# Scan kernel with a quantised FFN: FFN and weight products in single banks with a place each, group 1's softplus summed by TensorE, group 0's x1 normalised by ScalarE

## The edit

- `work_tiles()` builds the list of the two banks from the tables, so that each bank's product has a place of its own: the weights' twelve blocks, and the two halves of each gate and val product of group 0, can stand at different steps. The rounding of the weights is cut into halves (six of 1024 instead of three of 2048).
- Group 1's softplus: POOL's four operations and DVE's two go. ACT makes two more for each half (`softplus_rest`), PE sums the four terms as products with the identity into a bank `dl` (`softplus_sum`), DVE multiplies that bank by `u` (`delta_u`), and ACT copies it to `delta` (`delta_out`), which waits for DVE's.
- Group 0's x1 is normalised by ACT (`normalise_x1` at step 36) with a shift that POOL makes; DVE's step 35 now holds both the statistics and `ffn_input`.
- `scales` has two instructions instead of three, and tells ACT before DVE makes the output's scale.
- Nearly all places in the tables are chosen anew.

```diff
-PE_PROJ, ACT_U, ACT_PROJ, ACT_SPLIT = 10, 9, 14, (18, 20)
-PE_PRE, ACT_PRE = (15, 16), (17, 19)
-POOL_SOFTPLUS = (11, 12, 13, 14)
-DVE_SPLIT, DVE_DELTA = (13, 17), 27
+ACT_SPLIT = (18, 27)
+PE_PRE = (14, 18)
+ACT_MAG = (20, 21)
+ACT_LOG = (20, 24)
+ACT_REST = (20, 24)
+PE_SUMD = (21, 24)
+ACT_DELTA = (25, 28)
+DVE_SPLIT = (14, 22)
+DVE_DELTA = (23, 27)
...
-                link(nc.gpsimd.tensor_scalar(shift[:], mv[:, :, 0], -1.0, 1.0, ALU.mult, ALU.mult))
-                nc.gpsimd.tensor_tensor(shift[:], shift[:], nv[:, 1], ALU.mult).then_inc(s_rstd, 1)
+                v = shift[:, k, t0:t1]
+                link(nc.gpsimd.tensor_scalar(v, mv[:, t0:t1, 0], -1.0, 1.0, ALU.mult, ALU.mult))
+                nc.gpsimd.tensor_tensor(v, v, nv[:, 1, t0:t1], ALU.mult).then_inc(s_rstd, 1)
...
+            def softplus_rest(eh):
+
+                act.wait_ge(s_expln, 2 * (EH + eh) + 1)
+                link(nc.scalar.activation(du[:, 1, eh], mag[:, eh], ACT.Copy, bias=1.0))
+                nc.scalar.activation(du[:, 1, eh], du[:, 1, eh], ACT.Copy, bias=1.0, scale=-1.0).then_inc(s_wneg, 1)
+
+            def delta_out(eh):
+
+                t = wait_full(act, f"dl{eh}")
+                act.wait_ge(s_du, EH + eh + 1)
+                release(nc.scalar.activation(delta[:, 1, eh], t[:], ACT.Copy), f"dl{eh}")
...
+            def normalise_x1():
+
+                act.wait_ge(s_rstd, 2)
+                for t in range(GT):
+                    nc.scalar.activation(hn[:, t], x1[:, t], ACT.Identity, bias=shift[:, 1, t:t + 1],
+                                         scale=nv[:, 1, t:t + 1]).then_inc(s_hn, 1)
...
-            def deltas_rest():
-
-                dve.wait_ge(s_soft, len(POOL_SOFTPLUS))
-                link(nc.vector.tensor_tensor(delta[:, 1], du[:, 1], lnw[:], ALU.add))
-                nc.vector.tensor_tensor(du[:, 1], delta[:, 1], u[:, 1], ALU.mult).then_inc(s_du, EH)
+            def delta_u(eh):
+
+                t = wait_full(dve, f"dl{eh}")
+                nc.vector.tensor_tensor(du[:, 1, eh], t[:], u[:, 1, eh], ALU.mult).then_inc(s_du, 1)
...
+            def scales(row, src, t0, t1, done):
+
+                link(nc.vector.tensor_scalar(gam[:, src, t0:t1], gam[:, src, t0:t1], FLOOR, 1.0 / QMAX, ALU.max, ALU.mult))
+                nc.vector.reciprocal(gam[:, row, t0:t1], gam[:, src, t0:t1]).then_inc(done, 1)
...
-                dve.wait_ge(s_rstd, step + 1)
-                normalise(hn, x1, t0, t1, s_hn)
+                if g:
+                    dve.wait_ge(s_rstd, step + 1)
+                    normalise(hn, x1, t0, t1, s_hn)
...
+            def softplus_sum(eh):
+
+                name = f"dl{eh}"
+                t = work_tile(name)
+                pe.wait_ge(s_wneg, eh + 1)
+                for j, src in enumerate((mag[:, eh], du[:, 1, eh], lnw[:, eh], pre[:, eh])):
+                    last = nc.tensor.matmul(t[:], lhsT=ident[:], rhs=src, start=j == 0, stop=j == 3)
+                fill(last, name)
```

More of the change, by code:

```diff
@@ L104, in work_tiles @@
     first = ["inp", "ctx0", "conv0", "xin", "xproj", "dtw", "xc00", "conv1", "proj0", "pre00", "pre01", "ctx1"]
-    scans = ["xc10", "xc11", "proj1", "wsum", "pre10", "pre11", "z0", "z1"]
-    scans += [f"w{m}{k}" for m in "gvo" for k in range(4)]
     def tile(g, t, *kinds):
@@ L111, in tile @@
         return sum((names[kind] for kind in kinds), [])
-    scans += ["q00", "q01", "acol00"] + tile(0, 0, "gate") + tile(0, 1, "gate")
-    scans += tile(0, 0, "val") + tile(0, 1, "val") + tile(0, 0, "turn", "out") + ["z2", "z3"]
-    scans += tile(0, 2, "gate") + tile(0, 3, "gate") + tile(0, 1, "turn", "out")
-    scans += tile(0, 2, "val") + tile(0, 3, "val") + tile(0, 2, "turn", "out")
+    scans = []
+    for i in range(PE_OUT[-1] + 1):
+        if i % TAPS == 0 and i < EH * TAPS:
+            scans += [f"xc1{i // TAPS}"]
+        scans += [f"z{k}" for k in range(BG) if PE_Z[k] == i]
+        scans += ["proj1"] * (i == PE_PROJ) + ["wsum"] * (i == PE_WSUM)
+        scans += [f"pre1{eh}" for eh in range(EH) if PE_PRE[eh] == i]
+        scans += [f"dl{eh}" for eh in range(EH) if PE_SUMD[eh] == i]
+        scans += [f"w{'gvo'[k // 4]}{k % 4}" for k in range(12) if PE_ROWS[k] == i]
+        scans += ["q00", "q01", "acol00"] * (i == PE_COLS)
+        for t in range(GT - 1):
+            scans += tile(0, t, "turn") if PE_TURN[t] == i else []
+        for t in range(GT - 1):
+            scans += tile(0, t, "out") if PE_OUT[t] == i else []
+        scans += ["z2", "z3"] * (i == PE_ZLATE)
+        scans += [f"gate0{k // CH}{k % CH}" for k in range(CH * GT) if PE_GATE[k] == i]
+        scans += [f"val0{k // CH}{k % CH}" for k in range(CH * GT) if PE_VAL[k] == i]
     last = ["q10"]
@@ L525, in ffn_scale_parts @@
                 for m in range(2):
[L526 removed]
+                    last = nc.gpsimd.tensor_scalar(gam[:, 2 + m, ts], gam[:, 0, ts], wgam[:, m:m + 1], 1.0,
                                                    ALU.mult, ALU.mult)
@@ L565, in _ @@
                         skip_terms(1)
-                    if m in POOL_SOFTPLUS:
-                        softplus(POOL_SOFTPLUS.index(m))
                     if m == POOL_X1:
@@ L758, in _ @@
             projections(0)
-            softplus_parts(0, 0)
-            softplus_parts(0, 1)
+            for eh in range(EH):
+                magnitude(0, eh)
+                softplus_logs(0, eh)
             link(nc.scalar.activation(aneg[:], alog[:], ACT.Exp))
@@ L775, in _ @@
                     split_c(ACT_SPLIT.index(i))
-                if i in ACT_PRE:
-                    softplus_parts(1, ACT_PRE.index(i))
-                if i in ACT_ROUND:
-                    weight_round(ACT_ROUND.index(i))
-                if i in ACT_ROWS:
-                    for k in range(2):
-                        weight_rows(*divmod(2 * ACT_ROWS.index(i) + k, 4))
+                if i in ACT_MAG:
+                    magnitude(1, ACT_MAG.index(i))
+                if i in ACT_LOG:
+                    softplus_logs(1, ACT_LOG.index(i))
+                if i in ACT_REST:
+                    softplus_rest(ACT_REST.index(i))
+                if i in ACT_DELTA:
+                    delta_out(ACT_DELTA.index(i))
+                for k in range(6):
+                    if i == ACT_ROUND[k]:
+                        weight_round(*divmod(k, 2))
+                for k in range(12):
+                    if i == ACT_ROWS[k]:
+                        weight_rows(*divmod(k, 4))
                 if i in ACT_Z:
                     gates(ACT_Z.index(i))
+                if i == ACT_NORM:
+                    normalise_x1()
                 if i == ACT_RND:
@@ L1044, in _ @@
                     rest_of_c(DVE_SPLIT.index(i))
-                if i == DVE_DELTA:
-                    deltas_rest()
+                if i in DVE_DELTA:
+                    delta_u(DVE_DELTA.index(i))
                 if i in DVE_CLIP:
@@ L1358, in _ @@
                     pre_delta(1, PE_PRE.index(i))
-                if i in PE_ROWS:
-                    for k in range(2):
-                        weight_rows(*divmod(2 * PE_ROWS.index(i) + k, 4))
+                if i in PE_SUMD:
+                    softplus_sum(PE_SUMD.index(i))
+                for k in range(12):
+                    if i == PE_ROWS[k]:
+                        weight_rows(*divmod(k, 4))
                 if i == PE_COLS:
@@ L1372, in _ @@
                     gates(BG + 1)
-                if i in PE_GATE:
-                    ffn_products(0, PE_GATE.index(i), "gate")
-                if i in PE_VAL:
-                    ffn_products(0, PE_VAL.index(i), "val")
+                for k in range(CH * GT):
+                    if i == PE_GATE[k]:
+                        ffn_product(0, *divmod(k, CH), "gate")
+                for k in range(CH * GT):
+                    if i == PE_VAL[k]:
+                        ffn_product(0, *divmod(k, CH), "val")
             wait_weighed(pe, G * UNITS - 1)
```

110 lines of the change are left out of this document (58 added, 52 removed).

## What the kernel has to compute

```
x   = einsum(in_proj_w, hidden);  u = silu(causal_conv4(x) + conv_b)     # 256 channels
dt_lo, B, C = einsum(x_proj_w, u)
delta = softplus(dt_proj_w @ dt_lo + dt_proj_b)
for each of 16 states n, along the 256 tokens:
    state = state * exp(delta * A[n]) + (delta * u) * B[n]
    y    += state * C[n]
x1  = x + (y + D * u) * silu(layernorm(x))
h   = layernorm(x1)
q   = round(h * 127 / max|h|)           # one scale a token; weights rounded to -1, 0, 1
out = x1 + bit_linear(silu(bit_linear(h, gate)) * bit_linear(h, val), out)
```

## Where the time went without the edit

| | |
|---|---|
| median of 3 runs | 219.13 us (219.12 to 220.28) |
| profiled execution | 218.7 us, its span 216.8 us |
| busy of the span | DVE 81%, PE 69%, POOL 63%, ACT 62% |
| mean granted TensorE clock | 0.795 of full |

### One profiled run, no edit

One profiled execution on the slowest core, in us unless ns is written; L12 is line 12 of the kernel. 1 busy time (PEld: TensorE's weight loads), 2 busy tenths in 40 slices (PEclk: granted clock), 3 DMA queues, 4 the chain that ended last, 5 costly groups with the idle time before them and its releaser, 6 DMA issues.

```text
span 216.8 us, 2402 instructions
## 1 busy us (share of the span) xinstructions
PE 149.0 (69%) x706; PEld 92.4 (43%) x706; DVE 176.1 (81%) x269; ACT 133.4 (62%) x207; POOL 137.5 (63%) x134
## 2 busy tenths in 40 slices
PE   6983049871793687776107987737886478899983
PEld 5531035351451575566105444425463165335452
DVE  3787999959939969999999397996489998757771
ACT  2569656896189869761307579365975206286672
POOL 5039499997965994967849999993069004690000
PEclk9995558996555579696755587966699969999999
DMA  4994953450331110040024031322000000000002
GB/s 117 243 336 135 331 177 82 146 206 29 142 98 48 33 63 0 12 136 2 0 91 151 3 87 78 126 89 80 0 5 26 0 0 0 4 23 15 9 24 73
DMA packets 12689, 17.44 MB, mean 80 GB/s; under 512 B 3468, under 2 KB 9012, under 8 KB 12678
## 3 DMA queue, kind: packets, MB, share of 16 engines
q1 hardware_dynamic: 12678, 17.30, 24.9%
HBM read 16.11 MB, written 1.19 MB: 80 GB/s over the span
## 4 chain that ended last, share of the span: by engine, by line
DVE 22%; PE 21%; issue 8%; ACT 4%; POOL 2%; DVEq 0%; POOLq 0%
DVE state L934 4%; PE work L1275 4%; PE ysum L1189 4%; DVE wstate L944 3%; DVE gam L1015 2%; DVE xhat L849 2%; PE decay L1099 2%; DVE pool_state L934 2%; PE work L1099 2%; PE work L1282 2%; DVE wstage L1010 2%; PE work L1315 2%; PE decay L1275 1%; ACT gT L748 1%; PE cwide L1210 1%
## 5 line engine op out<-in xcount | busy, mean ns | idle before, releaser
L497 POOL TENSOR_TENSOR drive<-du,b_wide 128x1024 f32<-128x1024 f32 x31 | 73.8, 2395 | 3.1 <-DVE du L925 2.8
L679 ACT ACTIVATE decay<-delta,aneg 128x510 f32<-128x510 f32 x64 | 43.0, 685 | 29.5 <-DVE state L934 15.0
L934 DVE TENSOR_TENSOR_SCAN state<-decay,drive 128x512 f32<-128x512 f32 x44 | 52.4, 1208 | 2.7 <-ACT decay L679 2.4
L1189 PE MATMUL ysum<-ident,wstate 128*128 128x128 f32 x176 | 34.3, 343 | 9.8 <-DVE wstate L944 9.8
L1189 PEld LDWEIGHTS ysum<-ident,wstate 128*128 128x128 f32 x176 | 27.9, 180 | 18.0 <-DVE wstate L944 13.0
L944 DVE TENSOR_TENSOR wstate<-state,cwide 128x512 f32<-128x512 f32 x44 | 29.0, 662 | 7.5 <-issue 7.5
L507 POOL TENSOR_TENSOR pool_wstate<-pool_state,c_wide 128x1024 f32<-128x1024 f32 x10 | 23.6, 2361 | 13.7 <-PE ysum L1189 11.6
L1210 PE MATMUL cwide<-cparts,sel 128*128 128x512 bf16 x22 | 10.5, 476 | 26.0 <-DVE wstate L944 14.2
L934 DVE TENSOR_TENSOR_SCAN pool_state<-decay,drive 128x512 f32<-128x512 f32 x20 | 24.3, 1216 | 2.2 <-ACT decay L679 2.2
L1275 PE MATMUL work<-ternary,qT 128*128 128x512 bf16 x46 | 15.1, 416 | 3.8 <-ACT wstage L729 1.6
L1099 PE MATMUL work<-ident,wstage 128*128 128x128 f32 x80 | 12.5, 301 | 5.4 <-ACT ternary L703 2.8
(11 more groups left out here) (186 smaller groups left out, 290.5 us busy)
## 6 DMA issues: line engine op xcount, KB each, us to landing
b_wide<-bc_rows SPq DMA_DIRECT2D x16, 512.0 KB, 4.3
c_wide<-bc_rows SPq DMA_DIRECT2D x10, 256.0 KB, 3.4
x_in<-in_x SPq DMA_DIRECT2D x2, 512.0 KB, 4.0
wstage<-in_L_ffn_gate_w SPq DMA_DIRECT2D x1, 1024.0 KB, 7.6
wstage<-in_L_ffn_val_w SPq DMA_DIRECT2D x1, 1024.0 KB, 10.1
wstage<-in_L_ffn_out_w SPq DMA_DIRECT2D x1, 1024.0 KB, 8.9
ctx_in<-in_ctx SPq DMA_DIRECT2D x2, 256.0 KB, 3.7
out<-wtap SPq DMA_DIRECT2D x4, 128.0 KB, 1.7
```

Of the source, the lines that this page charges most:

```text
L497: nc.gpsimd.tensor_tensor(drive[:, m % NDR], du[:, m // NS], rows.unsqueeze(1).to_broadcast([P, EH, W]), ALU.mult).then_inc(s_drive, 1)
L679: nc.scalar.activation(v[:, :, 1:L], d[:, :, 1:L], ACT.Exp, scale=aneg[:, eh, n:n + 1]).then_inc(s_decay, 1)
L934: nc.vector.tensor_tensor_scan(dst, decay[i % ND][:], drive[:, i // EH % NDR, i % EH], 0.0, ALU.mult, ALU.add).then_inc(s_scan, 1)
L1189: last = nc.tensor.matmul(ysum[:, k, eh * P:(eh + 1) * P], lhsT=src[:, k * P:(k + 1) * P], rhs=ident[:], start=start and k % LB == 0, stop ...
```

## Timing with the edit

New time over old: 0.9553, so faster.

| | before | after |
|---|---|---|
| median of 4 runs | 219.7 us (219.12 to 220.4) | 209.94 us (209.29 to 210.49) |
| profiled execution, its span | 218.7, 216.8 us | 209.3, 207.3 us |
| mean granted TensorE clock | 0.795 | 0.848 |
| PE, POOL, ACT, DVE busy | 69, 63, 62, 81% | 71, 63, 67, 81% |

The ratio is 0.9553, with a 95% interval of 0.9506 to 0.9600. Forecast were 211.4 us and a range of 208.0 to 216.5. Some executions of a kernel had a lower mean granted clock and took over 1.5% longer than its fastest; medians in this document include them, ratios leave them out.

A forecast was written before the change was run, and what follows sets the result against it. DVE, busy 81% of the span, was taken as the bound, with its waits; lead terms summed to 7.7 us, taking the profiled 218.7 to 211.0, and 0.43 to the median gave 211.4 us, range 208.0 to 216.5.

The forecast's parts named there:

- ledger of DVE's lead: Whole kernel: the new order walked with old durations, summing DVE's lead over its old times to 7.7 us.
- no wait at `weigh` 40 (then faster): Sign of being wrong: the forecast had C for `weigh` 40 still late by about 2 us.
- terms of 0.7 for C of `weigh` 18: Steps 18 to 27: PE at half clock is late with C for `weigh` 18, -0.7 us.
- 1.3 for the first sums: Steps 18 to 27: first four softplus products, two at half clock, take 5.2 us and delay `weigh` 22, -1.3.
- G: The end of the gating, so called in both kernels; forecast at 94.6 us instead of 98.90.
- term of +1.4: G to `weigh` 40: C at G+22.4 where before it was G+23.8, a gain of 1.4 us, lead 5.7.
- first rival: Run behind G+14.5 is at full clock, so the wait at `weigh` 40 goes: 209.1 us or lower, chance 0.12.
- wait of 2.3: At `weigh` 40: DVE wants C at G+20.1 and gets it at G+22.4, 2.3 us of waiting.
- +1.6: `weigh` 40 to 54: a gain of 1.6 us, with C for `weigh` 54 at 150.6, lead 7.3.
- wait of 1.05: Between `weigh` 40 and 54: an old DVE wait of 1.05 us, forecast to stay.
- second rival: FFN of group 0: lead lost as a bank is held until `ffn_value(1, 1)` has read it; 215.8 us, chance 0.20.
- +0.4: From `weigh` 54 to the end, mostly shorter `scales` and the last tile: a gain of 0.4 us.

The follow-up runs named there:

- val_turn_early: Changed kernel with the read `ffn_value(1, 1)` and ACT's read of tile 0's turn each two steps earlier; 213.06 us (209.16 to 213.69), no ratio.
- sum_twice: Changed kernel with each half's four softplus products on PE issued twice, the first four thrown away; 215.9 us, ratio 0.9820.
- first_again: Rerun of the change's first half alone (group 1's softplus and its places; normalising, `scales` and FFN places as before); 213.63 us, ratio 0.9757 to the kernel before.
- norm_back: Changed kernel with group 0's x1 normalised on DVE again and `ffn_input` behind step 37, as before; 209.16 us, ratio 0.9573.
- input_late: Changed kernel with the largest value and ACT's normalising behind scans 36 and 37 instead of ahead of them; 207.06 us, ratio 0.9454.

## Looking back

### Why the prediction came out as it did

**Mechanism.** The ledger of DVE's lead was right in its places. Most listed signs are in the trace: no idle time behind scan 17, scan 28 at 80.1 (81 was said), a gap of 2.18 (2.1) ahead of scan 29, a clip 0 of 0.69 (0.7), 4.31 (4.3) ahead of the largest value, decay 22 late by 1.08 (1.1). Three do not come out: the wait of about 2 at `weigh` 40 is missing (the prediction listed "no wait at weigh 40 (then faster)" among the signs of being wrong), the wait at `weigh` 54 is 2.83 and not 4 to 5, and the last `weigh` comes 9.6 earlier and not 7.3.

**Step 18 to 28.** Scan 18's lead is 4.8 by the starts and 5.5 with the start (5.6). The terms of 0.7 for C of `weigh` 18 and 1.3 for the first sums were too large: measured are 0.2 and nothing. The first shrank because DVE came 0.9 later than forecast; C itself was not early (made at 62.70, forecast 62.4). Of the second, 0.7 is PE's clock: one term ran at half clock and not two, 4.5 us for the four instead of 5.2. The rest is again DVE, which asked for this C at 72.05 and not at 71.4. Together that makes scan 28's lead 5.9 instead of 5.0.

**G to weigh 40.** The term of +1.4 measured 1.9. C was made at G + 21.9 (115.49 + 0.39), not at G + 22.4. The clock rose at 113.15, and that was worth about 1.9, an estimate: the rows from there to C took 2.7 us, and the same rows at half clock in the kernel before 4.6 (118.10 to 122.73). Only 0.5 of it shows, because PE began 1.0 later than forecast and its rows took longer than the sum had allowed; at half clock throughout, C would have come at about G + 23.8, as late as before.

PE's late start comes from the `scales` row, which took 1.23 where the sum had 0.2, by way of scans, decays and rounding (rows above). DVE was held up by the same row, and by clip 2 (1.90 where the sum had 0.7): it was there at G + 21.8 and not at G + 20.1, so no wait is seen. So the first rival's mechanism came about in part: the clock rose and the wait of 2.3 went, but the waits inside `scales` and clip 2 took most of it back.

**Weigh 40 to 54.** +1.6 measured 2.4. DVE asked for C of `weigh` 54 at 145.8, as forecast (145.7), though `weigh` 40 had been 1.1 ahead of the forecast: the wait of 1.05 that was to stay had grown to 1.99, behind products at half clock (1.01 and 0.60 from 124.44; before, 0.59 and 0.38 from 131.28) and a later read by ACT, and 0.35 was left ahead of the output. C came at 148.56 and not at 150.6, so that the wait is 2.83 and not 4.9. PE had risen to full clock 6 us into its run, in which it stood still for 0.73. The rows from the rise to C took 4.2 us, and the same rows at half clock 7.4 in `val_turn_early` (145.05 to 152.48); the rise is worth about 3.2, an estimate, and without it C would have come 1.2 later than forecast. The second rival falls by its own sign, 10.5 us from the read to `weigh` 54 where over 14 would have spoken for it; without the rise it would have been near that, some 13.7.

**The end.** +0.4 measured 0.3, with its parts elsewhere: 0.4 came between `weigh` 54 and the last one (169.19 against 178.83 is a lead of 9.6), and the tail behind it took 0.1 back. At the last gating DVE waits 1.46 for PE's sums, which ran at half clock, in place of 0.75.

So the ledger's places were right, and the term that was mis-sized is PE's clock, taken from the old rows: about 0.7, 1.9 and 3.2 us at three places. The miss is smaller than these (1.5 us in the time, 1.7 by the profiled executions, 2.1 in the gain by medians) because other errors ran against it: PE's late start and DVE's waits inside `scales` and clip 2, the first `ffn_value`, and PE's own rows, which the sum had too short. That the forecast came as near as it did is in part luck. `sum_twice` shows that at the first place time on PE comes through whole. For the other two no run changes the clock by itself, and they are argued from the windows and rows only; `val_turn_early` has the slow clock at the last place, together with another order.

The rule that was weighed (the Trainium skill, "TensorE: Matmul & The Clock Gate", section "What's actually happening": activity releases the throttle) describes after's run from 109.5 and not before's, whose run held half clock for the 8.7 us of dense work from 117.26 to 126. As a chance it deserved more than the 0.12 that the rival had.

### What to carry to other kernels

Don't cost a changed order with the clock that the old order's rows had: work out both levels for each stretch that the change touches, and give both real weight, since the same rows rose early in `first_again` and late in the kernel before. Check a forecast term by term even when the total is near: here errors of 1 to 3 us cancelled. Moving work off the busiest engine yielded nothing here while the result was wanted at once; it paid when that engine's other work was put between (`norm_back` against `after` against `input_late`: 54.25, 54.70 and 51.7 us for one stretch). Doubling a suspected cost shows how much room a step has: here none.
